# Graph convolution, six layers: the order of sorted and gathered units in the first window of a layer

### Which function is being tuned?

```python
for l in range(6):
    W = ssp(edge_attr @ mlp_w1[l] + mlp_b1[l]) @ mlp_w2[l] + mlp_b2[l]   # ssp = softplus - log 2
    W = W * C[:, None]                                   # cutoff by edge length
    xf = h @ conv_w1[l]
    msg = xf[src] * W
    agg = segment_sum(msg, dst, num_segments=5000)
    h = h + (ssp(agg @ conv_w2[l] + conv_b2[l]) @ lin_w[l] + lin_b[l])
out = layernorm(x + h)
```

### What does the change do?

In window 0 of every layer the ten sorted units come first, in the order of their source blocks, and then the fourteen gathered units; the other windows keep their order. Sorted unit i reads node group i alone, and its pick now waits until the split rows of that group are written, instead of those of all ten groups.

```diff
-    assert src_blocks * TILE == SORTED * UNIT and wins % 2 == 0
+    assert src_blocks * TILE == SORTED * UNIT and GROUP_BLOCKS == UNIT_TILES and wins % 2 == 0
...
         at = [i * total // SORTED for i in range(SORTED)]
+        if w == 0:
+            at = range(SORTED)
         for i in range(total):
             steps.append(slot_now.pop(0) if i in at else dma_now.pop(0))
...
                 def pick_x(m, p, u):
                     b = sorted_steps.index(u)
                     pe.wait_ge(msg_done, ring_freed(m, p, sorted_steps, b, 1))
-                    pe.wait_ge(xf_split, m * (2 * groups) + groups * (p + 1))
+                    pe.wait_ge(xf_split, m * (2 * groups) + (groups * p + steps[u][2] + 1))
```

### Where does the old version spend its time?

The page is one execution under the profiler, slowest core; times in us unless marked ns, Lnnn a source line. Parts: engine busy times, 40 slices in busy tenths (PEclk is TensorE's granted clock), DMA queues, the critical chain, the costliest instruction groups (busy, mean ns, idle before and its releaser), DMA issues. The chain is left out here.

```text
span 7405.1 us, 213633 instructions
## 1 busy us (share of the span) xinstructions
PE 6622.7 (89%) x75173; PEld 5057.9 (68%) x75173; DVE 5225.2 (71%) x9359; ACT 4316.0 (58%) x6862; POOL 5233.7 (71%) x5297
## 2 busy tenths in 40 slices
PE   1555668999999999989999999999899999899997
PEld 1222226777767777767777777777677777677775
DVE  5777756777767777767777677777677777677776
ACT  1111116666656666656666666666566666566665
POOL 2665637777767777767777677777677777677774
PEclk9999999999999999999999999999999999999998
DMA  5777777777767777767777677777677777677776
GB/s 134 234 253 251 247 229 203 212 212 211 210 187 212 207 211 214 210 182 211 211 208 211 190 209 207 211 211 210 184 212 211 210 211 205 187 208 212 212 206 184
DMA packets 1063848, 1543.98 MB, mean 209 GB/s; under 512 B 257356, under 2 KB 602176, under 8 KB 1058888
## 3 DMA queue, kind: packets, MB, share of 16 engines
q1 hardware_dynamic: 858226, 1172.17, 51.2%
q0 software_dynamic: 169216, 340.01, 19.1%
q10 hardware_dynamic: 35350, 17.92, 0.9%
HBM read 1316.58 MB, written 215.52 MB: 207 GB/s over the span
## 5 line engine op out<-in xcount | busy, mean ns | idle before, releaser
L745 POOL DMA_INDIRECT xg<-xf_rows,src_all x4392 | 4314.8, 982 | 1540.0 <-issue 1389.9
L1361 PEld LDWEIGHTS p_w<-w_sb,ssp 128*128 128x128 f32 x16176 | 2133.4, 192 | 978.5 <-issue 876.5
L809 ACT ACTIVATE x_act<-p_lin 128x512 f32<-128x512 f32 x2024 | 1206.4, 596 | 1745.5 <-PE p_lin L1352 1730.5
L1352 PE MATMUL p_lin<-attr_sb,w_sb 101*128 101x512 f32 x4048 | 2169.7, 617 | 58.0 <-DVE ssp L1107 26.1
L1361 PE MATMUL p_w<-w_sb,ssp 128*128 128x128 f32 x16176 | 2141.5, 275 | 0.0
L1098 DVE TENSOR_TENSOR w_edge<-p_w,b_all 128x512 f32<-128x512 f32 x2022 | 1391.9, 688 | 643.0 <-PE p_w L1361 569.7
L813 ACT ACTIVATE x_act<-x_act,half_col 128x512 f32<-128x512 f32 x2024 | 1461.1, 722 | 65.7
L1107 DVE SCALAR_TENSOR_TENSOR ssp<-p_lin,x_act 128x512 f32<-128x512 f32 x2023 | 1387.6, 686 | 22.9 <-ACT x_act L813 19.5
L811 ACT ACTIVATE x_act<-x_act 128x512 f32<-128x512 f32 x2024 | 1276.3, 631 | 64.1
L1397 PE MATMUL p_win<-slot_hot,msg 128*128 128x168 f32 x7392 | 1213.8, 307 | 41.9 <-DVE msg L1121 39.5
L1397 PEld LDWEIGHTS p_win<-slot_hot,msg 128*128 128x128 f32 x7392 | 1074.5, 191 | 45.8 <-issue 43.3
(11 more groups left out here) (141 smaller groups left out, 2543.1 us busy)
## 6 DMA issues: line engine op xcount, KB each, us to landing
slot_hot<-slot_hots SPq DMA_DIRECT2D x928, 336.0 KB
attr_sb<-attr_t SPq DMA_DIRECT2D x1241, 200.0 KB
attr_sb<-slot_attr SPq DMA_DIRECT2D x927, 200.0 KB
pick<-slot_pick SPq DMA_DIRECT2D x844, 125.0 KB
onehot<-near_hot SPq DMA_DIRECT2D x1102, 64.0 KB
xg<-xf_rows,src_all POOLq DMA_INDIRECT x4392
slot_hots<-hots_new SPq DMA_DIRECT2D x154, 336.0 KB, 6.5
slot_rows<-zeros SPq DMA_DIRECT2D x28, 1144.0 KB, 10.7
```

The costliest lines, as they stand in the source:

```text
L745: nc.gpsimd.indirect_dma_start(out=xg[g % XG_BUFS][:, t * P:(t + 1) * P], out_offset=None, in_=xf_rows[p], in_offset=bass.IndirectOffsetOn ...
L809: nc.scalar.activation(x_act[s][:, :], p_lin[s][:, :], ACT.Abs).then_inc(abs_done, 1)
L1352: nc.tensor.matmul(p_lin[s][:, :], w1[w], attr_sb[j][0:lin_rows, :], start=True, stop=True).then_inc(lin_done, 1)
L1361: mm = nc.tensor.matmul(p_w[s][:, cols], ssp[s][:, cols], w2[p], start=True, stop=True)
```

### What were the times without the change?

| what | from the page of the kernel before |
|---|---|
| TensorE busy | 6622.7 us, 89% of the span |
| GpSimd busy | 5233.7 us, 71% |
| VectorE, ScalarE busy | 5225.2 us, 4316.0 us |
| gathers (L745), near and spill | 4392 of 982 ns and 336 of 985 ns |
| first filter matmul (L1352) | 2169.7 us in 2024 units, 1.07 us a unit |
| second filter matmul (L1361) | 2141.5 us in 2022 units, 1.06 us |
| window sum (L1397) | 1213.8 us in 924 units, 1.31 us |
| pick (L1371) | 715.2 us in 840 units, 0.85 us (0.84 in most) |
| near sum (L1386) | 504.3 us in 1098 units, 0.46 us |
| TensorE waiting for the split of `xf` (L1371 on L1172) | 2.0 us in all, 3 times |

### What did the forecast say?

GpSimd's gathers were taken to bound each layer from end to end. A first-layer loss of 8 to 12 us, with no wait in later layers, gave 7426 us, range 7412 to 7442.

### Did it help?

New time over old: 1.0032, so close to no change.

The changed kernel takes 7442.21 us, median of seven runs (7425.59 to 7446.84), against 7415.53 us for seven runs of the kernel before (7407.91 to 7423.84). The ratio is 1.0032, with a 95% interval of 1.0020 to 1.0043: slower. The profiled execution took 7437.32 us and its span is 7435.5 us, 30.4 us over the span of before.

The account below looks back on a forecast made before the run.

Parts of the forecast that it names:

- GpSimd's stream bounds a layer, and TensorE's and VectorE's waits for gathers are not on it: Whole layer: GpSimd's 788 gathers begin at the same store, so removing TensorE's and VectorE's layer-start waits saves no time.
- The narrower wait of a pick is worth next to nothing: TensorE's picks stand behind the last node group; waits on the split cost only 2.0 us in the whole run.
- The first layer loses 8 to 12 us because its first message comes 12 us after its first gather: First layer, 33rd gather: near message at about 1173 to 1177 us against 1165.5, so GpSimd loses 8 to 12 us.
- Later layers lose nothing, since their first message stands before the first gather: Later layers: near unit ends 38 to 41 us after the first gather, 33rd gather stands at 41.4: no wait.
- The strongest way to be clearly slower, 7447 us: Sorted units: late selection matrices add half a microsecond each; GpSimd waits some 16 us in first layer, 3 in five others.
- The sum, 10.5 us, 7426 us: Whole run: forecast time 7426 us, range 7412 to 7442, with GpSimd losing 8 to 12 us in the first layer.
- within 0.2%: Whole run: time within 0.2% of the kernel before, chance 0.59; slower by more 0.35, faster by more 0.06.

### Why was the prediction right in direction and short in size?

The main cause of the measured loss: GpSimd, whose gathers run without a break from a layer's start to its end, stands still in the first layer because its eight buffers are full while TensorE works through ten sorted units. The gap is 11.5 us in the first profile and, with the same ten units in front, 14.0 and 14.3 us in two later ones; in the first it lengthens that layer's gathers from 1014.3 to 1026.1 us, and nothing behind it gives the time back. With 11 buffers instead of 8 the gap is gone, those gathers take 1014.2 us, and the kernel runs at 0.9999 of the one before, interval 0.9988 to 1.0010; the kernel before gains nothing from 11 buffers (1.0000). With eight buffers and only six of the ten sorted units in front, the other four between gathered ones, it also runs at 0.9999.

Point by point:

- *GpSimd's stream bounds a layer, and TensorE's and VectorE's waits for gathers are not on it.* Right. VectorE's wait at a layer's second unit disappeared (19.8 us in all) and nothing got faster; its waits for gathers went from 125.8 to 136.8 us in all, less in the first window and more in the later ones.
- *The narrower wait of a pick is worth next to nothing.* Right: alone it measured a ratio of 0.9995, interval 0.9982 to 1.0008.
- *The first layer loses 8 to 12 us because its first message comes 12 us after its first gather.* Right in mechanism; that the size fits is partly luck, as two errors offset each other. The message came 11.97 us after the first gather (1140.13 against 1128.16 us). A sorted unit took 3.62 us, less than the 3.8 to 4.3 estimated, but the step from the first message to the second took 6.03 us, since the first window sum waited 2.41 us for its selection matrix. The gap was 11.5 us, 11.2 over an ordinary one. The kernel before has that wait too, 2.31 us, where it cost GpSimd nothing. When the whole change was run again on another chip, the wait for the matrix was 3.36 us, the first three messages came 7.89 and 4.60 us apart instead of 6.03 and 3.62, and the gap was 14.3 us; the matrix accounts for about 1 us of the 2.8 us more, and what else delayed those messages was not found.
- *Later layers lose nothing, since their first message stands before the first gather.* This step failed, by little: it was read from one layer start, and the layers do not start alike. In layer 3 VectorE waited 4.07 us for the layer's weights, its first message began 2.46 us after the first gather, and GpSimd lost 1.9 us; in layer 5 it lost 0.5 us. The trace of the kernel before showed this already: its layers 2, 4 and 6 have the first message 1.3 to 1.6 us ahead of the first gather, its layers 3 and 5 2.5 us behind it. The other side of the comparison was read from the first layer, too: the 33rd gather stands 41.4 us after the first there, but 40.1 to 40.9 us in the later layers. The prediction's sum is also not the same in both places: from the first message to the first near one it has 37 to 41 us in the first layer and 39 to 42 us in the later ones, and 37.8 and, in layer 3, 36.5 us were measured.
- *The strongest way to be clearly slower, 7447 us: the selection matrices come late at every sorted unit, half a microsecond each.* The time came near it, the mechanism did not: TensorE waited for a matrix once, in the first layer, and the sorted units behind took 3.62 us each.
- *The sum, 10.5 us, 7426 us.* Too small: 7442.21 us, level with the upper edge of the range (7442), and "within 0.2%" was called the likeliest case where the ratio is 1.0032, interval 1.0020 to 1.0043. The gap and the small ones account for some 14 us (11.2, 1.9 and 0.5) of the 26.7 us between the medians. When the whole change was run again, it measured 1.0019, interval 1.0009 to 1.0029, which is about the gap. The rest of the first measurement is not settled. In its profile it stands as a start of the first gather 4.1 us later, boundaries 8.7 us longer and 3.3 us in the gathers of the other layers beside their small gaps; 7.5 of the 8.7 us lie between a layer's last gather and the message that uses it. The start varies between 1124 and 1141 us over the eight profiles of all kernels run, and the boundaries between 124 and 134 us, up to 130.4 us with the order of before. Three profiles with all ten sorted units first and eight buffers lie at 129 to 134 us, so a small part of it may belong to the order.

The Trainium skill, in "DMA: Bandwidth & Descriptors", section "Anatomy of one DMA — SWDGE (gpsimd) path", says that DMA engines do not wait on semaphores: a wait stands on the sequencer that issues the transfer, before it is handed over. The trace agrees: the 11.51 us stand on GpSimd in front of the 33rd gather, and every gather behind it in program order is late by as much.

### What carries over to other kernels?

Before units are moved so that a busy engine need not wait for a producer, ask which of the two ends the stage; if the producer runs without a break, its consumer's waits cost nothing. Then count how long the producer runs on its free buffers (here 32 gathers, about 40 us) against how long the new order keeps the first buffer occupied (here ten units of 3.62 us behind a start of 12 us). Take that start from every kind of stage start in the trace, the cold one above all, and either deepen the ring or let consumers in before it fills; both, 11 buffers for 8 and four of the ten sorted units put between gathered ones, took the loss away here.

### What did the runs show that was not expected?

The time from the end of a layer's last gather on GpSimd to the message that uses it varied from 4.7 to 10.8 us over the layers of the eight profiles, and the boundary, from that gather's end to the next layer's first gather, with it, from 23.2 to 29.2 us; what lies behind the message took 18.3 to 20.2 us in each. In all but two of the 48 layers (8.7 and 10.8 us) the message itself waited for the gather. Loads for the next layer are under way at that moment (TensorE waits 0.4 to 2.3 us for attributes there in the profiles of before and after), but no run isolated that.
